# Weighing the values of two groups of heads back to back in the first attention, with three buffers of numerators

## The chip, the cores and the metric

The kernel runs on one core of a Trainium2 chip. The metric is the time of one execution on the device in microseconds (us), as the median of several runs. Times inside an execution come from one profiled execution and count from its first instruction.

The engines are named as in the profile: PE is TensorE (matmuls), PEld its weight loads, ACT is ScalarE, DVE is VectorE, POOL is GpSimd, SP is SyncE, which here only issues DMA transfers. Each engine works through its own queue in order, and semaphores tie them together.

## The reference, cut to what matters

The program has two transformer layers over 16 sequences of 256 tokens with 128 features. The change touches only the attention of the first layer, and the transfers for the experts behind it:

```python
qkv = x @ W_w.T + W_b                                  # x: (16, 256, 128), layer-normed
q, k, v = ...                                          # 16 heads of 8 features each
attn = einsum('bhqd,bhkd->bhqk', q, k) / sqrt(128)
attn = where(causal, -inf, attn) + bias                # a bias for each head and distance
w = softmax(attn, axis=-1)
o = einsum('bhqk,bhkd->bhqd', w, v)
out = o @ proj_w.T + proj_b
y = layernorm(x + out) * ln_g + ln_b
```

After it, each token goes through one of eight experts (128 to 512, gelu, 512 to 128), chosen by a router from the same normed input. The second layer (retention-like attention, top-2 of eight experts and a shared one) follows and is not touched.

## The kernel before, in words

**The unit of work.** There are 16 sequences, called batches b here, and four groups of four heads in each, called quads. The loop over `n` from 0 to 63 (L851) is one step for each quad; `b, g = divmod(n, 4)`. A step takes its four heads x = 0 to 3 in order, and does for each:

- `score` (L697): two matmuls for the head x of the quad `n + 2`, two steps ahead, into one of three banks `p_s`. Only the causal part is computed, so a head has 256 + 128 columns. The operands `a_stacks` are a split of q and k into three bf16 parts, stacked over 72 rows.
- on DVE `row_max` (L1045): adds the bias, negates, takes the minimum of each row (two custom operations and the reading of their accumulators), and writes `high` and `low`, of which there are three sets.
- on POOL `subtract_max` (L1346): subtracts that value for three of the four heads of a quad at once. The fourth head goes through `exponent` (L948) on ACT, two activations.
- `turn` (L707): three transposes of the head x of quad `n` into one of two banks `p_t`. It waits until ACT has read the head two places before (`prob_ok` at least n - 1, counting heads).
- on ACT `numerator` (L955): the exponential, or for the fourth head a copy, of the bank into `prob`, the numerators. It waits for `weighed`, the count of quads whose numerators have been used, at least m - 1 for quad m, as there are two sets of numerators.
- `weigh` (L721): multiplies the values of one quad with its numerators. Its matmuls use 32 columns of the array each, four heads side by side. A quad takes four matmuls of 256 columns (L732) and four of 128 (L736); two quads share a half of the bank `p_o`, the first starting the sums and the second ending them. In every step n from 1 on, `weigh(n - 1)` stands behind the fourth turn (L859), and the last one behind the loop.

**The other work of a batch** stands between the heads, at fixed places (g, x): on PE `project` of batch b + 2 at (0, 2), the transposes of the weighed values `turn_o` at (1, 2) and, normalised, `turn_on` at (2, 2), `project_o` at (3, 1), and `values` of the next batch at (3, 2). On ACT `copy_o` at (1, 0), `first_part` at (1, 1), `second_part` at (2, 2), `copy_ot` at (2, 3), and `read_v` at (3, 3). On DVE halves of `rest` at (1, 3) and (2, 1), `normalise` at (2, 0), `third_part` at (2, 3), `residual` at (3, 2). In the first steps DVE also computes the routing to the experts, two or so small operations for each head.

**The way of the operands.** The three parts of q and k are written out by SP (`spill`, L553, three transfers for a batch) and read back stacked (`stack`, L563, four transfers, two for each half of the heads). For batch b + 2 they are ready for writing at (2, 3) of batch b, and needed by the scores at (2, 0) of batch b + 1.

**SP's order.** After the operands of all batches SP waits for the owners of the expert tiles, and loads the weights of the first four tiles of the experts (`e_load_w`, 514 KB and a bias row spread over the partitions, 64 KB) into `e_ws`, which holds four. It then waits for all scattered tokens and loads the rows of three tiles (`e_load_x`); after these come rows and, once a tile is done, further weights in turn. The tiles of experts begin on PE with `e_turn` (L773), `e_up` (L783) and `e_down` (L800).

No planner is at work: the order on each engine is the order in which the code issues it.

Of the kernel before, what the change touches and what calls it, by code (L numbers as in the profile page):

```python
# [11 lines left out]
ACT = mybir.ActivationFunctionType  # L12
X = mybir.AxisListType.X

P = 128
B, S = 16, 256
# [27 lines left out]
QUAD = 4  # L44
# [77 lines left out]
def wait_if(eng, sem, value):  # L122

    if not isinstance(value, int) or value > 0:
        eng.wait_ge(sem, value)
# [306 lines left out]
def first_half(nc, R, D, f):  # L432

    tag = "a0_"
    quads, args, banks = H // QUAD, 3, 3
    last = B * quads
    subtracted = EXP_FIRST
    e_tiles, e_ahead, C = ROUTED0, AHEAD[0], F0 // P
# [1 line left out]
    with ExitStack() as ctx:  # L440
        sem, sem_m = Sems(nc, ctx), Sems(nc, ctx)

        def sb(name, shape, dt=F32):
            return ctx.enter_context(nc.sbuf_tensor(tag + name, shape, dt))

        def ps(name):
# [8 lines left out]
        high = [f.cos_sin_as_high] + [sb(f"high{r}", [P, QUAD, S]) for r in range(1, args)]  # L455
        top = [sb(f"top{r}", [P, 2, QUAD]) for r in range(args)]
        prob_more = sb("prob_more", [P, 2 * QUAD - 2, S + P])
        prob = [f.w_sh_as_prob + [prob_more[:, x, :] for x in range(QUAD - 2)],
                [prob_more[:, QUAD - 2 + x, :] for x in range(QUAD)]]
        o_raw, o_n, o_t = sb("o_raw", [P, 2, S]), sb("o_n", [P, 2, P]), sb("o_t", [P, S])  # L460
        rden = sb("rden", [P, 2 * H])
        fill = [sb(f"fill{u}", [P, FILLED, XROW]) for u in range(2)]
        e_ws = sb("e_ws", [P, e_ahead * D["W"][0].shape[2]])
        bias_q = f.shared_as_bias
        e_w = [e_ws[:, D["W"][0].shape[2] * r:D["W"][0].shape[2] * (r + 1)] for r in range(e_ahead)]
        e_x_in = [fill[0][:, 2 * r:2 * r + 2, :] for r in range(XRING)]
# [124 lines left out]
        def e_load_x(sp, i):  # L591
            r = i % XRING
            wait_if(sp, s["e_turned"], i - XRING + 1)
            wait_if(sp, s["e_ids_ok"], i - XRING + 1)
            if i == 0:
                sp.wait_ge(fill_sent[0], 16 * len(range(0, FILLS0 + FILLS1, 2)))
            sp.dma_start(e_x_in[r][:, 0:pieces(ORDER0, i), :],
                         D["slots0"][rows_of(ORDER0, i), :].rearrange("(p t) d -> p t d", p=P)
                         ).then_inc(e_x_ready[r], 16)

        @block.sync
        def _(sp):
            load_x(sp, 0)
            load_x(sp, 1)
            sp.dma_start(R.w_qkv[:], D["w_qkv"]).then_inc(s["w_in"], 16)
            sp.dma_start(R.b_qk[:], D["b_qk"]).then_inc(s["w_in"], 16)
            sp.dma_start(R.gate_w[0][:], D["gate_W"]).then_inc(s["w_in"], 16)
            for g in range(2, NG):
                load_x(sp, g)
            sp.dma_start(R.gb[:], wide("gate_b", E)).then_inc(s["c_in"], 16)  # L610
            sp.dma_start(R.b_v[:], D["b_v"]).then_inc(s["c_in"], 16)
            sp.dma_start(R.w_proj[:], D["w_proj"]).then_inc(s["c_in"], 16)
            sp.dma_start(R.b_proj[:], wide("b_proj", P)).then_inc(s["c_in"], 16)
            sp.dma_start(R.ln_g[:], wide("ln_g", P)).then_inc(s["c_in"], 16)
            sp.dma_start(R.ln_b[:], wide("ln_b", P)).then_inc(s["c_in"], 16)
            sp.dma_start(R.gate_w[1][:], D["Wr"]).then_inc(s["c_in"], 16)
            sp.dma_start(R.rb[:], wide("rb", E)).then_inc(s["c_in"], 16)
            for b in range(B):
                spill(sp, b)
                stack(sp, b, 0)  # L620
                stack(sp, b, 1)
                if b == 2:
                    sp.dma_start(R.w_x1[:], D["w_x1"]).then_inc(s["w_x1_in"], 16)
            sp.wait_ge(s["owned"], 1)
            for i in range(e_ahead):
                e_load_w(sp, i)
            sp.wait_ge(R.scattered, 16 * NT)
            for i in range(XRING):
                e_load_x(sp, i)
            for i in range(XRING, e_tiles):  # L630
                e_load_x(sp, i)
                if i > e_ahead:
                    e_load_w(sp, i - 1)
            e_load_w(sp, e_tiles - 1)
            sp.wait_ge(s["w_x1_in"], 16)
            for u in range(2):
                sp.wait_ge(fill_sent[u], 16 * len(range(u, FILLS0 + FILLS1, 2)))
            sp.wait_ge(s["y_ok"], B)
            tables_m(sp)
            sp.wait_ge(s["s_ok"], NT)  # L640
            for r in range(XRING):
                sp.wait_ge(R.arrived[r], landed_all(ORDER0, XRING, r))
            sync_m(sp)
            sync_2(sp)
# [76 lines left out]
        def weigh(pe, m):  # L721
            b, g = divmod(m, quads)
            i2, i1 = divmod(g, 2)
            pe.wait_ge(s["prob_ok"], QUAD * (m + 1))
            if g == 0:
                pe.wait_ge(s["v_ok"], 2 * (b + 1))
                if b < 2:
                    pe.wait_ge(s["ones_ok"], 4)
                wait_if(pe, s["o_raw_ok"], b)

            def early(x, start, stop):
                return pe.matmul(p_o[32 * x:32 * (x + 1), S * i2:S * (i2 + 1)], va[b % 2][:, 0, i1, i2, x, :],  # L732
                                 prob[m % 2][x][:, 0:S], start=start, stop=stop)

            def late(x):
                return pe.matmul(p_o[32 * x:32 * (x + 1), S * i2 + P:S * (i2 + 1)], va[b % 2][:, 1, i1, i2, x, :],  # L736
                                 prob[m % 2][x][:, S:S + P], start=False, stop=False)

            if i1 == 0:
                for x in range(QUAD):  # L740
                    early(x, True, False)
            for x in range(QUAD):
                mm = late(x)
            if i1 == 1:
                for x in range(QUAD):
                    mm = early(x, False, True)
            mm.then_inc(s["weighed"], 1)
# [78 lines left out]
        @block.tensor  # L826
        def _(pe):
            pe.wait_ge(s["flags"], 3)
            keep_warm(pe, WARM_FIRST)
            pe.wait_ge(s["flags"], 6)  # L830
            turn_x(pe, 0)
            turn_x(pe, 1)
            project(pe, 0)
            values(pe, 0)
            for g in range(2, NG):
                turn_x(pe, g)
                if g == 4:
                    project(pe, 1)
                gate(pe, g - 2)
                keep_warm(pe, WARM_GROUP)  # L840
            project_bv(pe)
            gate(pe, NG - 2)
            keep_warm(pe, WARM_LAST)
            gate(pe, NG - 1)
            keep_warm(pe, WARM_LAST)
            for x in range(QUAD):
                score(pe, 0, x)
            project(pe, 2)
            for x in range(QUAD):
                score(pe, 1, x)  # L850
            for n in range(last):  # L851
                b, g = divmod(n, quads)
                for x in range(QUAD):
                    if n + 2 < last:
                        score(pe, n + 2, x)
                    turn(pe, n, x)
                    if n == 0 and x == 1:
                        rank(pe)
                    if n and x == WEIGHED:  # L859
                        weigh(pe, n - 1)  # L860
                    if (g, x) == (0, 2) and 0 < b < B - 2:
                        project(pe, b + 2)
                    if (g, x) == (1, 2) and b:
                        turn_o(pe, b - 1)
                    if (g, x) == (2, 2) and b:
                        turn_on(pe, b - 1)
                    if (g, x) == (3, 1) and b:
                        project_o(pe, b - 1)
                    if (g, x) == (3, 2) and b + 1 < B:
                        values(pe, b + 1)  # L870
            weigh(pe, last - 1)
            e_turn(pe, 0)
            e_turn(pe, 1)
            e_up(pe, 0)
            turn_o(pe, B - 1)
            e_tile(pe, 0)
            turn_on(pe, B - 1)
            e_tile(pe, 1)
            project_o(pe, B - 1)
            for i in range(2, e_tiles):  # L880
                e_tile(pe, i)
            tensor_m(pe)
            tensor_2(pe)
# [71 lines left out]
        def numerator(act, m, x):  # L955
            n = QUAD * m + x
            act.wait_ge(s["turned"], n + 1)
            wait_if(act, s["weighed"], m - 1)
            if x == EXP_FIRST:
                act.activation(prob[m % 2][x], p_t[n % 2][:, 0:S + P], ACT.Copy).then_inc(s["prob_ok"], 1)  # L960
            else:
                act.activation(prob[m % 2][x], p_t[n % 2][:, 0:S + P], ACT.Exp, scale=-1.0).then_inc(s["prob_ok"], 1)  # L962

        def copy_o(act, b):
            act.wait_ge(s["weighed"], quads * (b + 1))
# [1173 lines left out]
```

## Time and profile before

| what | value |
|---|---|
| runs: median (lowest to highest of 3) | 661.69 us (661.42 to 665.27) |
| profiled execution, span | 660.8 us |
| profiled execution, as a run is timed | about 661.7 us, 0.9 around the span |
| PE busy | 602.2 us (91%) |
| PEld busy | 496.5 us (75%) |
| DVE busy | 445.6 us (67%) |
| POOL busy | 425.6 us (64%) |
| ACT busy | 370.7 us (56%) |
| steps of the first attention | about 42 to 286 us |
| tiles of the first experts, from | 286 us |

The span is the time from the first to the last instruction. Busy is the time in which an engine had an instruction in work; PE's instructions overlap each other, so its busy time holds parts in which nothing new is started. The share of the whole span is a mean over stages of very different kinds.

### The profile page before, as it was taken

The numbers are of one execution on the slowest core, as the hardware profiler recorded it, in microseconds if no ns is written. First come the engines' busy times: TensorE is split into PE (matmuls) and PEld (weight loads), VectorE is DVE, ScalarE is ACT, GpSimd is POOL, SyncE is SP. The second block draws the span as 40 slices with busy tenths as digits, with TensorE's granted clock in tenths as the row PEclk, the third lists the DMA queues.
The fourth block names the chain that finished last, engine by engine and source line by source line (L and its number), as shares of the span: only waits on it lengthen the run. The fifth ranks groups of instructions, "written<-read, shape, count | busy, mean of one in ns | idle before, by whom it ended". The sixth has DMA issues, their size and how long they took to land.

```text
span 660.8 us, 15192 instructions
## 1 busy us (share of the span) xinstructions
PE 602.2 (91%) x4762; PEld 496.5 (75%) x4762; DVE 445.6 (67%) x1839; ACT 370.7 (56%) x905; POOL 425.6 (64%) x484
## 2 busy tenths in 40 slices
PE   7987999999999999999999269788999799999996
PEld 4765677777777777689888258777999699999972
DVE  6489877888877778637887394956777244434458
ACT  6654788888888878763334275523555533333322
POOL 8365568868888888826776492467777146666620
PEclk9967999999999999999999755999999799999999
DMA  8534645445554455537778410062111258888357
GB/s 262 160 98 150 203 144 162 149 145 172 166 157 150 156 159 161 184 93 219 235 236 246 144 48 1 1 210 85 55 60 54 72 159 236 263 251 261 100 174 228
DMA packets 67998, 102.57 MB, mean 155 GB/s; under 512 B 9328, under 2 KB 45680, under 8 KB 67920
## 3 DMA queue, kind: packets, MB, share of 16 engines
q1 hardware_dynamic: 58016, 76.81, 39.8%
q0 software_dynamic: 7168, 16.40, 7.0%
q10 hardware_dynamic: 2736, 8.41, 3.2%
q8 instruction: 39, 0.64, 0.4%
q14 instruction: 39, 0.32, 0.2%
HBM read 68.40 MB, written 33.18 MB: 154 GB/s over the span
## 4 chain that ended last, share of the span: by engine, by line
PE 69%; DVE 16%; DMA 5%; issue 3%; POOL 3%; ACT 3%; SPq 0%; DVEq 0%; ACTq 0%; POOLq 0%
PE a_p_s L1655 7%; PE a_p_s L1678 4%; PE a_p_s L704 4%; DMA a_stacks<-parts 4%; PE a_p_o L732 4%; PE a_p_t L717 4%; PE a_p_t L719 3%; PE a_p_t L718 3%; PE a_p_t L1718 3%; PE a_p_misc L1667 2%; PE a_p_qk L1667 2%; PE a_p_t L1655 2%; PE a_p_s L795 2%; PE a_p_o L736 2%; PE a_p_t L810 2%
## 5 line engine op out<-in xcount | busy, mean ns | idle before, releaser
L1054 DVE CUSTOM_DVE_ANT_0 a_high<-a_p_s,f_shared 128x256 f32<-128x256 f32 x168 | 70.5, 420 | 31.5 <-PE a_p_s L705 31.1
L1575 POOL DMA_INDIRECT tok<-a_e_ws,a_stacks x64 | 61.9, 968 | 45.8 <-DVE a_e_ws L1899 33.0
L1350 POOL TENSOR_TENSOR a_high<-a_high,a_top 128x768 f32<-128x768 f32 x42 | 61.8, 1470 | 34.3 <-DVE a_top L1054 34.0
L962 ACT ACTIVATE a_prob_more<-a_p_t 128x384 f32<-128x384 f32 x128 | 63.1, 495 | 30.4 <-PE a_p_t L719 28.7
L704 PE MATMUL a_p_s<-a_stacks 72*128 72x256 bf16 x256 | 72.4, 284 | 8.4 <-DVE a_top L1054 6.2
L1568 POOL DMA_INDIRECT slots<-k_xn,k_pos x64 | 64.9, 1014 | 22.4 <-issue 18.6
L1891 DVE TENSOR_TENSOR a_e_ws<-a_p_s,a_e_ws 128x512 f32<-128x512 f32 (+1 forms) x39 | 25.1, 644 | 65.2 <-ACT a_e_ws L1797 65.2
L1393 POOL DMA_INDIRECT tok<-a_fill,a_e_ids x39 | 38.9, 998 | 30.0 <-DVE a_fill L1281 18.9
L705 PE MATMUL a_p_s<-a_stacks 72*128 72x128 bf16 x256 | 57.0, 223 | 0.0
L1655 PE MATMUL a_p_s<-a_fill,a_stacks 128*128 128x256 f32 (+1 forms) x236 | 54.5, 368 | 0.0
L1350 POOL TENSOR_TENSOR f_cos_sin<-f_cos_sin,a_top 128x768 f32<-128x768 f32 x22 | 32.3, 1469 | 29.7 <-DVE a_top L1054 29.5
L717 PE MATMUL a_p_t<-k_ident,a_low 128*128 128x128 f32 x168 | 48.2, 287 | 0.4 <-ACT f_w_sh L962 0.3
L1054 DVE CUSTOM_DVE_ANT_0 f_cos_sin<-a_p_s,f_shared 128x256 f32<-128x256 f32 x88 | 37.2, 422 | 16.4 <-PE a_p_s L705 16.2
L704 PEld LDWEIGHTS a_p_s<-a_stacks 72*128 72x128 bf16 x256 | 25.6, 100 | 30.1 <-DVE a_top L1054 19.5
L1054 DVE CUSTOM_DVE_ANT_0 a_low<-a_p_s,f_shared 128x128 f32<-128x128 f32 x168 | 47.9, 285 | 0.0
L897 ACT ACTIVATE f_shared<-f_shared 128x512 f32<-128x512 f32 (+1 forms) x46 | 25.2, 565 | 40.3 <-DVE f_shared L1268 40.1
L718 PE MATMUL a_p_t<-k_ident,a_high 128*128 128x128 f32 x168 | 46.4, 276 | 0.0
L719 PE MATMUL a_p_t<-k_ident,a_high 128*128 128x128 f32 x168 | 46.3, 276 | 0.0
L1655 PEld LDWEIGHTS a_p_s<-a_fill,a_stacks 128*128 128x128 f32 x236 | 40.6, 196 | 3.7
L1054 DVE DVE_READ_ACCUMULATOR2_ANT a_top<- 128x1 f32 x512 | 42.3, 83 | 0.0
L962 ACT ACTIVATE f_w_sh<-a_p_t 128x384 f32<-128x384 f32 x64 | 31.3, 491 | 18.5 <-PE a_p_t L719 16.6
L732 PE MATMUL a_p_o<-a_prob_more,a_va 128*32 128x256 f32 x384 | 40.1, 386 | 0.0
(335 smaller groups left out, 1841.7 us busy)
## 6 DMA issues: line engine op xcount, KB each, us to landing
a_stacks<-parts SPq DMA_DIRECT2D x64, 288.0 KB
a_stacks<-in_W SPq DMA_DIRECT2D x39, 384.0 KB, 3.9
a_e_ws<-in_W SPq DMA_DIRECT2D x23, 514.0 KB
slots<-a_fill ACTq DMA_DIRECT2D x19, 432.0 KB, 2.5
parts<-a_part SPq DMA_DIRECT2D x32, 192.0 KB, 2.5
a_stacks<-slots SPq DMA_DIRECT2D x29, 144.0 KB, 3.2
a_fill<-slots SPq DMA_DIRECT2D x19, 144.0 KB, 2.4
k_x<-in_x SPq DMA_DIRECT2D x8, 256.0 KB, 4.5
```

Source lines behind the costliest of these rows:

```text
L704: pe.matmul(p_s[n % banks][:, 0:S], q[:, P:S], k, start=True, stop=True)
L705: pe.matmul(p_s[n % banks][:, S:S + P], q[:, 0:P], k[:, 0:P], start=True, stop=True).then_inc(s["scored"], 1)
L717: pe.transpose(bank[:, 0:P], low[r][:, x, :], R.ident[:])
L718: pe.transpose(bank[:, P:S], high[r][:, x, 0:P], R.ident[:])
L719: pe.transpose(bank[:, S:S + P], high[r][:, x, P:S], R.ident[:]).then_inc(s["turned"], 1)
L732: return pe.matmul(p_o[32 * x:32 * (x + 1), S * i2:S * (i2 + 1)], va[b % 2][:, 0, i1, i2, x, :], prob[m % 2][x][:, 0:S], start=start, stop ...
L962: act.activation(prob[m % 2][x], p_t[n % 2][:, 0:S + P], ACT.Exp, scale=-1.0).then_inc(s["prob_ok"], 1)
L1054: dve.tensor_tensor_reduce(out=out[:, x, :], in0=p_s[n % banks][:, cols], in1=bias_q[:, h, at], scale=-1.0, scalar=3.0e38, op0=ALU.add, op ...
L1350: pool.tensor_tensor(arg[:, 0:subtracted, :], arg[:, 0:subtracted, :], top[r][:, t, 0:subtracted].unsqueeze(2).to_broadcast([P, subtracted ...
L1568: pool.indirect_dma_start(D["slots1"], bass.IndirectOffsetOnAxis(ap=R.pos[n][:, t:t + 1], axis=0), R.xn[:, t, :], None).then_inc(done, 16)
L1575: pool.indirect_dma_start(D["tok1"], bass.IndirectOffsetOnAxis(ap=x_in[r][:, k, P:P + 1].bitcast(I32), axis=0), y_out[r][:, k, :], None).t ...
L1655: mm = pe.matmul(ph[u][c // 2][:, c % 2 * SLOTS:c % 2 * SLOTS + n], w[r][:, c * P:(c + 1) * P], x_t[u][:, 0:n], start=True, stop=True)
```

## The change

There are three sets of numerators in place of two. The third lies in the second half of `e_ws`, where the weights of the expert tiles 2 and 3 land. `weigh` is issued only in even steps, then for two quads in a row, n - 2 and n - 1; behind the loop come the last two. A numerator waits for `weighed` at least m - 2. SP loads the weights of the tiles 0 and 1 where it loaded four, then the rows of three tiles, and then waits for `weighed` at least 63 before it loads the weights of the tiles 2 and 3; the rows of tile 3 and all after them stand behind that.

```diff
-    quads, args, banks = H // QUAD, 3, 3
+    quads, args, banks, probs = H // QUAD, 3, 3, 3
...
+        third = 2 * D["W"][0].shape[2]
+        prob = [f.w_sh_as_prob + [prob_more[:, x, :] for x in range(QUAD - 2)],
+                [prob_more[:, QUAD - 2 + x, :] for x in range(QUAD)],
+                [e_ws[:, third + (S + P) * x:third + (S + P) * (x + 1)] for x in range(QUAD)]]
...
             sp.wait_ge(s["owned"], 1)
-            for i in range(e_ahead):
+            for i in range(2):
                 e_load_w(sp, i)
             sp.wait_ge(R.scattered, 16 * NT)
             for i in range(XRING):
                 e_load_x(sp, i)
+            sp.wait_ge(s["weighed"], last - 1)
+            for i in range(2, e_ahead):
+                e_load_w(sp, i)
             for i in range(XRING, e_tiles):
                 e_load_x(sp, i)
...
-                                 prob[m % 2][x][:, 0:S], start=start, stop=stop)
+                                 prob[m % probs][x][:, 0:S], start=start, stop=stop)
...
-                    if n and x == WEIGHED:
+                    if n and n % 2 == 0 and x == WEIGHED:
+                        weigh(pe, n - 2)
                         weigh(pe, n - 1)
...
+            weigh(pe, last - 2)
             weigh(pe, last - 1)
...
-            wait_if(act, s["weighed"], m - 1)
+            wait_if(act, s["weighed"], m - probs + 1)
```

## Rows read from the trace of the kernel before

**Rows 1.** Busy us of each engine in one stretch (instructions), clock, DMA share, GB/s.
```profile
core 0: us, PE busy (x) PEld busy (x) DVE busy (x) ACT busy (x) POOL busy (x), PEclk, DMA share, GB/s
130.00:160.00 30.00, 29.88 (x333) 22.43 (x326) 23.61 (x141) 24.82 (x64) 24.49 (x25) 1.00 0.50 158
```

**Rows 2.** Timeline of PE, one batch: start us, us, engine line operation out<-in.
```profile
118.72 0.28 PE L704 MATMUL a_p_s<-a_stacks 72*128 72x256 bf16 x1
...
119.23 0.28 PE L704 MATMUL a_p_s<-a_stacks 72*128 72x256 bf16 x1
...
121.72 0.41 PE L732 MATMUL a_p_o<-f_w_sh,a_va 128*32 128x256 f32 x2
...
123.86 0.30 PE L717 MATMUL a_p_t<-k_ident,a_low 128*128 128x128 f32 x1
...
125.67 0.43 PE L736 MATMUL a_p_o<-a_prob_more,a_va 128*32 128x128 f32 x8
...
126.46 0.28 PE L704 MATMUL a_p_s<-a_stacks 72*128 72x256 bf16 x1
...
129.29 0.41 PE L732 MATMUL a_p_o<-f_w_sh,a_va 128*32 128x256 f32 x2
...
130.08 0.28 PE L704 MATMUL a_p_s<-a_stacks 72*128 72x256 bf16 x1
...
130.26 0.28 PE L717 MATMUL a_p_t<-k_ident,a_low 128*128 128x128 f32 x1
...
130.85 0.30 PE L717 MATMUL a_p_t<-k_ident,a_low 128*128 128x128 f32 x1
...
131.43 0.30 PE L717 MATMUL a_p_t<-k_ident,a_low 128*128 128x128 f32 x1
...
132.00 0.44 PE L763 MATMUL a_p_misc<-k_ident,a_o_n 128*128 128x128 f32 x2
...
132.87 0.43 PE L736 MATMUL a_p_o<-a_prob_more,a_va 128*32 128x128 f32 x8
...
133.66 0.28 PE L704 MATMUL a_p_s<-a_stacks 72*128 72x256 bf16 x1
```

**Rows 3.** Timeline of ACT in the same batch, with idle time before where there was any.
```profile
121.95 0.48 ACT L960 ACTIVATE a_prob_more<-a_p_t 128x384 f32<-128x384 f32 x1
122.33 0.44 ACT L944 ACTIVATE a_va<-a_p_qk 128x128 f32<-128x128 f32 x2
...
127.17 0.49 ACT L962 ACTIVATE a_prob_more<-a_p_t 128x384 f32<-128x384 f32 x1 [0.90 <-PE a_p_t L719]
...
128.40 0.85 ACT L928 ACTIVATE a_part<-a_p_qk,k_b_qk 128x256 bf16<-128x256 f32 x2
129.12 0.52 ACT L962 ACTIVATE a_prob_more<-a_p_t 128x384 f32<-128x384 f32 x1
129.49 0.55 ACT L952 ACTIVATE a_high<-a_high,a_top 128x256 f32<-128x256 f32 x1
...
130.18 0.53 ACT L960 ACTIVATE a_prob_more<-a_p_t 128x384 f32<-128x384 f32 x1
130.79 1.10 ACT L962 ACTIVATE f_w_sh<-a_p_t 128x384 f32<-128x384 f32 x2
```

**Rows 4.** Timeline of PE at the end of the stage: the last two weighings.
```profile
284.43 0.41 PE L732 MATMUL a_p_o<-f_w_sh,a_va 128*32 128x256 f32 x2
...
285.87 0.44 PE L780 MATMUL a_p_qk<-k_ident,a_fill 128*128 128x128 f32 x2
```

**Rows 5.** Waits of PE's weight loads, whole span: us in total, times, longest.
```profile
PEld a_p_o L732 <- issue: 5.4, 31, 0.3
```

**Rows 6.** Timeline of SP: the writing of one batch's operands.
```profile
119.68 1.46 SPq L561 DMA_DIRECT2D parts<-a_part  x3
```

**Rows 7.** Waits of PE's weight loads for transfers, whole span.
```profile
PEld a_p_s L704 <- DMA a_stacks<-parts: 3.7, 7, 0.9
```

**Rows 8.** DMA issues: size of one, median us from issue to landing.
```profile
a_stacks<-in_W SPq DMA_DIRECT2D x39, 384.0 KB, 3.9
```

**Rows 9.** Timeline of PE: the first matmuls of expert tile 2.
```profile
293.60 1.89 PE L795 MATMUL a_p_s<-a_high,a_e_ws 128*128 128x256 f32 x8
```

More of the change, by code:

```diff
@@ L457, in first_half @@
         prob_more = sb("prob_more", [P, 2 * QUAD - 2, S + P])
-        prob = [f.w_sh_as_prob + [prob_more[:, x, :] for x in range(QUAD - 2)],
-                [prob_more[:, QUAD - 2 + x, :] for x in range(QUAD)]]
         o_raw, o_n, o_t = sb("o_raw", [P, 2, S]), sb("o_n", [P, 2, P]), sb("o_t", [P, S])
@@ L732, in early @@
                 return pe.matmul(p_o[32 * x:32 * (x + 1), S * i2:S * (i2 + 1)], va[b % 2][:, 0, i1, i2, x, :],
-                                 prob[m % 2][x][:, 0:S], start=start, stop=stop)
+                                 prob[m % probs][x][:, 0:S], start=start, stop=stop)
             def late(x):
                 return pe.matmul(p_o[32 * x:32 * (x + 1), S * i2 + P:S * (i2 + 1)], va[b % 2][:, 1, i1, i2, x, :],
-                                 prob[m % 2][x][:, S:S + P], start=False, stop=False)
+                                 prob[m % probs][x][:, S:S + P], start=False, stop=False)
             if i1 == 0:
@@ L957, in numerator @@
             act.wait_ge(s["turned"], n + 1)
-            wait_if(act, s["weighed"], m - 1)
+            wait_if(act, s["weighed"], m - probs + 1)
             if x == EXP_FIRST:
-                act.activation(prob[m % 2][x], p_t[n % 2][:, 0:S + P], ACT.Copy).then_inc(s["prob_ok"], 1)
+                act.activation(prob[m % probs][x], p_t[n % 2][:, 0:S + P], ACT.Copy).then_inc(s["prob_ok"], 1)
             else:
-                act.activation(prob[m % 2][x], p_t[n % 2][:, 0:S + P], ACT.Exp, scale=-1.0).then_inc(s["prob_ok"], 1)
+                act.activation(prob[m % probs][x], p_t[n % 2][:, 0:S + P], ACT.Exp, scale=-1.0).then_inc(s["prob_ok"], 1)
         def copy_o(act, b):
```

## The prediction

> **What bounds the kernel now.** I began with the busy time by stretches. In the steady part of the first attention TensorE is busy for 29.9 of 30 us at full granted clock, ScalarE for 24.8, VectorE for 23.6 and GpSimd for 24.5 [rows 1]. That looks like a stage that TensorE sets, with room on the others. But a matmul's record covers its own latency, so a full row does not say that TensorE never stands. I therefore read one batch in order of time, first on TensorE [rows 2], then on ScalarE [rows 3].
>
> A batch has four steps (g = 0 to 3). I cut it into stretch A (steps 1 and 2: 126.46 to 133.66, 7.20 us) and stretch B (steps 3 and 0: 118.72 to 126.46, 7.74 us); together 14.94 us [rows 2]. A head issued without a wait costs TensorE 0.51 us (118.72 to 119.23), its first turn starting 0.18 after its score (130.08 to 130.26). Every step ends with a weighing: 125.67 to 126.46 and 129.29 to 130.08, 0.79 us each [rows 2].
>
> The reader should see in rows 3 that ScalarE does not rest between 127.17 and 130.79: numerator, copy of the weighed values, numerator, first part of the next batch (128.40), numerator (129.12), the two exponents (129.49), numerator (130.18). No row there carries an idle time. A turn needs the numerator two heads back, because two banks hold the turned arguments: the numerator of 130.18 takes 0.53, ends at 130.71, and the turn of the head after next starts at 130.85, 0.14 later [rows 2, 3]. So the second head of step 2 is released by ScalarE, and the weighing at 129.29 lies beside that work. It costs nothing where it stands. That is the fact on which I decide.
>
> **The change: less work for TensorE.** Two weighings already stand back to back, at the very end of the stage: from 284.43 to the transposes at 285.87, 1.44 us [rows 4]. Apart they take 1.58, so a pair saves 0.14. Before a lone weighing the weight load is idle 0.17 us on average (5.4 us over 31) [rows 5]; one of two such entries goes, of which I take 0.10, between 0 and 0.17. That makes 0.24 a pair (0.14 to 0.31). There are 31 new pairs, so TensorE is spared 7.4 us (4.3 to 9.6).
>
> The Trainium skill, in "TensorEngine Tiling (Array Packing)", section "Key Properties", says that changing the tiling mode drains the engine. The weighing uses 32 columns at a time and its neighbours 128, and row 284.43 against the lone ones agrees with it; by that rule alone the change is a gain of the size of the first rival below.
>
> **Stretch A without its inner weighing.** Offsets count from its first score (126.46 = 0). Until the weighing at 2.83 nothing is changed. The score of step 2 then starts at 2.73 instead of 3.62. Its turn waits for the numerator of 129.12, which takes 0.52: 129.78, offset 3.32 (before 3.80). The next turn waits for the numerator of 130.18, and so starts at 4.39, exactly as before: the 0.88 us that the weighing took have become a wait. ScalarE reaches step 2's first numerator at 4.09 (0.37 after 3.72, as from 129.12 to 129.49) instead of 4.33; it ends 0.55 later at 4.64, and allows the third turn from 4.78. TensorE's own pace gives 4.39 + 0.51 = 4.90 (before 4.97, the row of 131.43). Turning the normalised values waited for VectorE until 132.00 (5.54), 1.92 after the step's score; now it can start at 5.23, since 2.73 + 1.92 is 4.65. From there to the weighing 0.87 stay, so the pair starts at 6.10 and, with 1.44, ends at 7.54. Before: 7.20. **Plus 0.34 us.**
>
> **Stretch B.** The weighing at 121.72 (offset 3.00) goes. The score of step 0 starts at 2.90, its turn at 3.08, and the arguments are turned 0.53 later (127.17 less the turn at 126.64), at 3.61. ScalarE is then on the values of 122.33, two copies with 0.44 busy, and takes the new numerator at about 4.0. It allows the third turn at 4.0 + 0.49 + 0.14 = 4.63, against 123.86, or 5.14: 0.51 earlier. All behind it keeps its distances: the pair starts at 6.95 - 0.51 = 6.44 and ends at 7.88. Before: 7.74. **Plus 0.14 us.**
>
> So a batch grows by 0.48 to 15.42 us: each stretch ends with 1.44 us of weighing in place of 0.79, 1.30 more in the open, and taking out the inner ones brings what follows forward by only 0.31 and 0.51. Batches 1 to 13 have all this work; half of batch 1 is laden with routing on VectorE, and 14 and 15 lack the projections or the scores and give waiting heads less to wait for. 12.5 x 0.48 = **+6.0 us**.
>
> **Waits for the stacked scores' operands.** SyncE sends the parts at 119.68 and the score of step 2 needs them back at 130.08, 10.40 us later [rows 2, 6]. Seven times they came late, 3.7 us idle in total [rows 7], of which about 0.2 each is the ordinary gap behind a weighing: 2.3 us lost. With the new order that score is asked for earlier in the stretch, but it may come until about 3.3 without delaying anything, since the turns behind it wait for ScalarE. The sending lies at offset 8.1 of stretch A (119.68 less 111.52, the start of the stretch before 118.72), so 15.42 + 3.3 - 8.1 = 10.6 us are there, 0.2 more. Five of the seven still lose, less: I take **-1.0 us** (0 to -2.3).
>
> **Weights of experts 2 and 3.** They leave the attention and wait on SyncE for the first weighing of the last pair, about 285.3. Queued behind them are the rows of tile 3 and later. The nearest transfer, 384 KB, lands after 3.9 us [rows 8]; 514 KB by that is 5.2, so 290.5 for the first, and its tile starts at 293.60 [rows 9]. If the two ran strictly one after the other, the second and tile 3's rows would be there near 295.7, 2.1 late. I take 0 (0 to +2.1), since the two transfers may overlap and the second is wanted a tile later.
>
> **Edits at no cost.** The third set of numerators lies in memory that these weights leave free. A numerator now waits for the weighing three steps back, which the pair before it has completed whenever the step begins. The first weighing of a batch waits for the copy of the values before, done long ahead. GpSimd subtracts two steps ahead, and is idle for 5.5 of 30 us [rows 1]; if that cover were gone, each step would wait for it. VectorE has 6.4 us of 30 free.
>
> **Sum:** +6.0 - 1.0 + 0 = +5.0, bounds +3.7 (all the lateness regained) to +8.1 (none of it, and the weights late). The profiled execution spans 660.8 us, 0.9 below the median of 661.69 (the rest lies around the span). 660.8 + 5.0 is 665.8 in span, **666.6** as the runs are timed.
>
> **Rival 1: TensorE is the bound.** Its row is full and every us spared comes back: 661.7 - 7.4 = 654.3. It decides if the second turn of step 2 starts before offset 4.39, at 3.8 say. For it: 29.9 of 30 us. Against it: the 0.14 between a numerator's end and that turn. The Trainium skill, "Perfetto Trace Analysis", section "Identifying the Most-Contended Engine", has one optimise the engine of highest occupancy first, with the caution that TensorE's busy share is a poor measure; by the first half this rival comes true, and rows 2 and 3 side with the caution. Chance 0.07.
>
> **Rival 2: nothing measurable.** The three sets give ScalarE more freedom than I think, or the gap of 0.14 shrinks, and the loss of 0.48 a batch falls to between -0.1 and 0.2. 659.5 to 664. Chance 0.18.
>
> **Rival 3: the transfers take over.** The operands come late in most batches because they are asked for earlier, with none of the 2.3 us recovered and 2 more lost, and the experts' weights are 2.1 late: 661.7 + 6.0 + 4.1 = 671.8, from 669 up. For it: the lateness of 0.9 in rows 7. Chance 0.10.
>
> **Rival 4: the change does not pair as it says**, because a wait for numerators splits the pair. The first weighing of a pair needs numerators a whole step old, the second those of the step before, complete before this step's last turn. Then 1.58 instead of 1.44: +1.8 more, 668.4. Chance 0.03.
>
> **Numbers.** My forecast, slower by 2.5 to 7 us, has 0.62. The range 660.5 to 669.8 takes in the bounds of the sum and most of rivals 2 and 4, and leaves out rival 1 and most of rival 3. A change of 1% (6.6 us) is what a measurement of this kernel can tell from none: faster 0.06, within 0.77, slower 0.17 (rivals 3 and 4, and the upper end of the sum).
>
> **What would show it.** In the changed profile stretches A and B should last 7.54 and 7.88 us; the second turn of step 2 should follow a numerator's end by 0.14; ScalarE should be idle for over 0.5 us beside each pair; a pair should take 1.44 us; the expert stage should keep its length. A period under 14.9 us would make the forecast wrong in its main step, one above 15.6 would point to rival 3.

## The result, and the profile after

The changed kernel takes 667.74 us (664.97 to 672.76 over 4 runs), the kernel before 661.56. The ratio, estimated from all runs of both, is 1.0111, 95% interval 1.0066 to 1.0155; the medians alone give 1.0093. It is slower, by about what was forecast (666.6). A second measurement gave 1.0108 (1.0056 to 1.0160). Its profiled execution spans 663.2 us, 2.4 more than before; the other three executions of this measurement spanned 665.7 to 671.0, so this one was the shortest. Why the trace shows less than the runs comes below.

First the stretch of the attention that answers [rows 1], busy time by windows (columns as there):

```profile
130.00:160.00 30.00, 28.44 (x320) 22.33 (x319) 23.76 (x140) 23.58 (x61) 23.82 (x24) 1.00 0.49 153
```

TensorE was busy for 29.88 of 30 us and is now for 28.44, at the same full clock. An engine that gets less work and then stands idle for 1.5 us in 30 was not what set the pace.

Next the timeline of TensorE in one batch, which answers [rows 2]. Stretch A begins at 127.10, stretch B at 134.59; line 709 is the score, 722 the first turn, 768 the turning of the normalised values, 737 and 741 the weighing. A bracket is idle time before the row, and what ended it:

```profile
127.10 0.28 PE L709 MATMUL a_p_s<-a_stacks 72*128 72x256 bf16 x1
...
130.42 0.30 PE L722 MATMUL a_p_t<-k_ident,a_low 128*128 128x128 f32 x1 [0.25 <-ACT a_prob_more L969]
...
131.49 0.30 PE L722 MATMUL a_p_t<-k_ident,a_low 128*128 128x128 f32 x1 [0.38 <-ACT a_prob_more L967]
...
132.34 0.38 PE L768 MATMUL a_p_misc<-k_ident,a_o_n 128*128 128x128 f32 x2
...
133.15 0.64 PE L737 MATMUL a_p_o<-a_e_ws,a_va 128*32 128x256 f32 x8
...
134.59 0.28 PE L709 MATMUL a_p_s<-a_stacks 72*128 72x256 bf16 x1
...
139.16 0.30 PE L722 MATMUL a_p_t<-k_ident,f_decay 128*128 128x128 f32 x1
...
140.98 0.64 PE L737 MATMUL a_p_o<-a_prob_more,a_va 128*32 128x256 f32 x8
...
142.42 0.28 PE L709 MATMUL a_p_s<-a_stacks 72*128 72x256 bf16 x1
```

The reader should look at the two brackets: where the inner weighing stood, TensorE now waits for ScalarE. The second turn of step 2 starts at 131.49 - 127.10 = 4.39 us, the offset at which it started before [rows 2]: up to there, nothing of the 0.88 us taken out was gained. Behind it some is: the third turn starts at 4.91, against 4.97 before, and the pair at 6.05, where the weighing that closed the stretch stood at 6.41.

ScalarE in stretch A, which answers [rows 3] (line 969 is the numerator, 974 the copy of the weighed values, 935 the first part, 959 the exponents, 967 the fourth head):

```profile
127.81 0.49 ACT L969 ACTIVATE f_w_sh<-a_p_t 128x384 f32<-128x384 f32 x1 [1.55 <-PE a_p_t L724]
128.20 0.59 ACT L974 ACTIVATE a_o_raw<-a_p_o 128x512 f32<-128x512 f32 x1
...
129.04 0.85 ACT L935 ACTIVATE a_part<-a_p_qk,k_b_qk 128x256 bf16<-128x256 f32 x2
129.76 0.52 ACT L969 ACTIVATE a_prob_more<-a_p_t 128x384 f32<-128x384 f32 x1
130.13 0.55 ACT L959 ACTIVATE a_high<-a_high,a_top 128x256 f32<-128x256 f32 x1
130.53 0.44 ACT L959 ACTIVATE a_low<-a_low,a_top 128x128 f32<-128x128 f32 x1
130.82 0.53 ACT L967 ACTIVATE a_prob_more<-a_p_t 128x384 f32<-128x384 f32 x1
131.19 0.54 ACT L969 ACTIVATE a_prob_more<-a_p_t 128x384 f32<-128x384 f32 x1
```

From 127.81 to 131.19 ScalarE never rests. Ahead of it stands an idle time of 1.55 us (0.90 before): beside the pair ScalarE has nothing to do, since it has read what was turned, and the next turn stands behind the pair on TensorE.

A second difference is in the experts. SyncE at the start of their stage, then TensorE's turning of tile 3, after and before:

```profile
289.03 0.35 SPq L590 DMA_DIRECT2D a_e_ws<-in_W  x1
...
291.02 0.34 SPq L590 DMA_DIRECT2D a_e_ws<-in_W  x1
...
291.98 1.32 SPq L599 DMA_DIRECT2D a_fill<-slots  x3
```
```profile
297.31 0.44 PE L785 MATMUL a_p_qk<-k_ident,a_fill 128*128 128x128 f32 x2 [0.81 <-DMA a_fill<-slots]
```
```profile
293.38 0.38 PE L780 MATMUL a_p_qk<-k_ident,a_fill 128*128 128x128 f32 x2
```

The rows are issued at 291.98, behind two sets of weights, and used 5.3 us later, after a wait of 0.8. The turning of tile 3 starts 8.49 us after the stage's first turning (288.82), where it was 7.51 before (285.87 to 293.38): 1.0 us later. The stage from its first turning to its last matmul, by the instructions of these lines (count, shortest, median and longest duration in ns, first and last start; lines 780 and 810 before, 785 and 815 after):

```profile
L780 PE MATMUL a_p_qk<-k_ident,a_fill x39: 272/273/327, 285.9 to 358.9; 128*128 128x128 f32 x39
L810 PE MATMUL a_p_t<-a_e_ws,f_shared x160: 272/275/348, 291.4 to 366.9; 128*128 128x128 f32 x160
```
```profile
L785 PE MATMUL a_p_qk<-k_ident,a_fill x39: 272/273/333, 288.8 to 363.7; 128*128 128x128 f32 x39
L815 PE MATMUL a_p_t<-a_e_ws,f_shared x160: 272/276/348, 294.3 to 371.7; 128*128 128x128 f32 x160
```

Before, the stage starts at 285.9 and lasts 81.0 us; after, it starts at 288.8 and lasts 82.9. So at its start the changed kernel is 2.9 us behind and at its end 4.8. Of the 1.9 us in between, 1.0 stands ahead of tile 3's turning. The other 0.9 lies behind it, and the experiments show below that a stage varies by that much without the change.

The span is only 2.4 longer because the rest of the program, which the change does not touch, was quicker in this execution: from the last matmul above to the end it took 293.9 us before (366.9 to 660.8) and 291.5 after (371.7 to 663.2). Part of that is the second layer's attention, 92.5 us at a granted clock of 0.99 of full speed, against 94.7 at 0.97 before; its experts were 2 us quicker too, and the work ahead of it 2 us slower (windows of the kernel before, then of the changed one):

```profile
429.20:523.90 94.70, 86.80 (x529) 78.22 (x529) 60.77 (x119) 42.65 (x133) 65.73 (x68) 0.97 0.28 94
```
```profile
436.00:528.50 92.50, 86.20 (x531) 77.57 (x530) 60.46 (x117) 42.54 (x133) 65.73 (x68) 0.99 0.28 94
```

### The profile page after: what moved, and what is told of

Its sections match the earlier page's. It is cut to its first block, busy times and chain, and to the rows that moved or that the text cites. A ratio compares the mean times of both kernels' runs of the same rounds, so it can differ in the third digit from the quotient of the medians.

```text
span 663.2 us, 15188 instructions
## 1 busy us (share of the span) xinstructions
PE 595.5 (90%) x4762; PEld 498.0 (75%) x4762; DVE 449.6 (68%) x1839; ACT 367.4 (55%) x905; POOL 424.9 (64%) x484
## 4 chain that ended last, share of the span: by engine, by line
PE 67%; DVE 14%; ACT 7%; issue 5%; DMA 3%; POOL 3%; SPq 0%; DVEq 0%; ACTq 0%; POOLq 0%
PE a_p_s L1662 7%; PE a_p_t L722 4%; PE a_p_o L737 4%; PE a_p_s L1685 4%; PE a_p_s L709 3%; PE a_p_t L724 3%; PE a_p_t L723 3%; PE a_p_misc L1674 2%; PE a_p_qk L1674 2%; PE a_p_t L1662 2%; PE a_p_t L1725 2%; PE a_p_o L741 2%; PE a_p_t L815 2%; PE a_p_s L800 2%; PE a_p_s L1623 2%
## 5 line engine op out<-in xcount | busy, mean ns | idle before, releaser
L969 ACT ACTIVATE a_prob_more<-a_p_t 128x384 f32<-128x384 f32 x85 | 42.1, 497 | 22.5 <-PE a_p_t L724 22.3
L1662 PE MATMUL a_p_s<-a_fill,a_stacks 128*128 128x256 f32 (+1 forms) x236 | 52.8, 360 | 0.0
L969 ACT ACTIVATE a_e_ws<-a_p_t 128x384 f32<-128x384 f32 x63 | 31.2, 498 | 16.8 <-PE a_p_t L724 16.6
L722 PEld LDWEIGHTS a_p_t<-k_ident,a_low 128*128 128x128 f32 x168 | 23.8, 141 | 17.1 <-issue 10.7
```

Of the source, the lines that this page charges most:

```text
L722: pe.transpose(bank[:, 0:P], low[r][:, x, :], R.ident[:])
L969: act.activation(prob[m % probs][x], p_t[n % 2][:, 0:S + P], ACT.Exp, scale=-1.0).then_inc(s["prob_ok"], 1)
L1662: mm = pe.matmul(ph[u][c // 2][:, c % 2 * SLOTS:c % 2 * SLOTS + n], w[r][:, c * P:(c + 1) * P], x_t[u][:, 0:n], start=True, stop=True)
```

## The experiments

**The changed kernel again** (no edit).

> The changed kernel once more, for a second trace and an interval. My theory (ScalarE sets the pace inside each stretch of two steps, so the weighings were hidden and now stand in the open): period of a batch in the attention 15.32 us again, against 14.93, and a time 0.5 to 1.1% above the kernel before. If the first trace was an accident of one execution, the period falls back below 15.

Ratio 1.0108 (1.0056 to 1.0160), span 667.1. The undisturbed stretches A took 7.50 us, all stretches B 7.83 or 7.84. The stages:

```profile
L785 PE MATMUL a_p_qk<-k_ident,a_fill x39: 272/273/329, 290.3 to 365.2; 128*128 128x128 f32 x39
L815 PE MATMUL a_p_t<-a_e_ws,f_shared x160: 272/275/348, 295.8 to 373.2; 128*128 128x128 f32 x160
```
```profile
435.60:530.30 94.70, 86.78 (x530) 78.21 (x528) 60.81 (x119) 42.72 (x133) 65.75 (x68) 0.97 0.28 94
```

The attention now ends 4.4 us later than before, the expert stage again lasts 82.9, and the second layer's attention 94.7 at 0.97, as in the kernel before. The sum, 6.3 us, is the difference of the spans (667.1 less 660.8) and close to what the runs say. So the quicker second layer of the first trace does not come with the change. Here the turning of tile 3 waits 0.4 us for its rows, and starts 8.07 us into the stage.

**Inner weighings left out of the kernel before.**

> The kernel before with the weighings of the even quads left out altogether, those that stand inside the stretches of two steps (half of the weighed values are missing; each weighing left starts its own sums, and the unused columns of the values hold ones so that all stays finite). My theory: what is left out was mostly hidden beside ScalarE's numerators, so stretch B (from the first score of step 3 to the first score of step 1) goes from 7.74 to about 7.23 us, not further, and stretch A from 7.20 to about 6.9, if the operands are not late. Rival (TensorE is the bound): each stretch loses the whole 0.88 us, so B 6.86 and A 6.32.

The main lines of the edit; besides them each weighing that is left starts its own sums, as the expectation says.

```diff
-                    if n and x == WEIGHED:
+                    if n and n % 2 == 0 and x == WEIGHED:
                         weigh(pe, n - 1)
...
-            mm.then_inc(s["weighed"], 1)
+            mm.then_inc(s["weighed"], 2)
...
-            wait_if(act, s["weighed"], m - 1)
+            wait_if(act, s["weighed"], (m - 1) // 2 * 2)
```

The starts of stretch A and B, of B again, and of the next A, on TensorE's timeline:

```profile
122.21 0.28 PE L704 MATMUL a_p_s<-a_stacks 72*128 72x256 bf16 x1
...
129.06 0.28 PE L704 MATMUL a_p_s<-a_stacks 72*128 72x256 bf16 x1
...
158.34 0.28 PE L704 MATMUL a_p_s<-a_stacks 72*128 72x256 bf16 x1
...
165.51 0.28 PE L704 MATMUL a_p_s<-a_stacks 72*128 72x256 bf16 x1
```

Stretch A takes 6.85 us (6.9 expected, 6.32 if TensorE were the bound) and stretch B 7.17 (7.23 against 6.86). Of the 0.88 us of a lone weighing (0.79, and an estimated 0.1 of entering it), leaving it out brings 0.35 in A and 0.57 in B. The remainder, 0.53 and 0.31, was hidden beside other engines' work. This is the most direct proof of the forecast's main step, on the kernel before itself. It also shows that the weighing was hidden in part only, where the forecast's text says that it costs nothing.

**Thin numerators, changed kernel and kernel before.** The same cut in both:

```diff
+            wide = S + P if m < 4 else P
...
-                act.activation(prob[m % probs][x], p_t[n % 2][:, 0:S + P], ACT.Exp, scale=-1.0)...
+                act.activation(prob[m % probs][x][:, 0:wide], p_t[n % 2][:, 0:wide], ACT.Exp, scale=-1.0)...
```

> The changed kernel with the numerators of ScalarE cut to 128 of 384 columns from the second batch on (two thirds of the numerators are left out; the old ones are used again). To be read beside the kernel before with the same cut. My theory: with ScalarE's part shortened by some 0.2 us a head, the pair's loss vanishes: period about 14.5 us, the same as the kernel before with this cut or up to 0.2 less. Rival (the pairs cost by themselves, through the third set or the bank of the sums, whatever ScalarE does): the period stays 0.4 us above that of the kernel before with the cut.

> The kernel before with the numerators of ScalarE cut to 128 of 384 columns from the second batch on (two thirds of the numerators are left out), the partner of the changed kernel with the same cut, whose undisturbed stretches took 7.07 (A) and 7.31 us (B), 14.38 together. My theory: without ScalarE's full numerators the pair's loss is gone, so this kernel takes 14.4 to 14.6 us a batch, no less than its partner. Rival (pairs cost by themselves): this one is again 0.4 us shorter, 14.0.

TensorE's timeline at the start of stretch A, the start of stretch B and its end. With the pairs:

```profile
155.83 0.28 PE L709 MATMUL a_p_s<-a_stacks 72*128 72x256 bf16 x1
...
162.91 0.28 PE L709 MATMUL a_p_s<-a_stacks 72*128 72x256 bf16 x1
...
170.22 0.28 PE L709 MATMUL a_p_s<-a_stacks 72*128 72x256 bf16 x1
```

With single weighings:

```profile
158.72 0.28 PE L704 MATMUL a_p_s<-a_stacks 72*128 72x256 bf16 x1
...
165.70 0.28 PE L704 MATMUL a_p_s<-a_stacks 72*128 72x256 bf16 x1
...
173.24 0.28 PE L704 MATMUL a_p_s<-a_stacks 72*128 72x256 bf16 x1
```

Pairs: 7.08 + 7.31 = 14.39. Single: 6.98 + 7.54 = 14.52. With full numerators pairs cost 0.39 us a batch (15.32 against 14.93); with thin ones they save 0.13. The gain is all in B (0.23); A is still 0.10 longer with pairs. So the pair is no dearer by itself, and what made it lose is ScalarE's part of the loop. These are stretches without a late transfer; most stretches A of both kernels had one, and their whole times (663.69 and 665.19, one run each) say nothing finer.

**First part moved beside the pair** (changed kernel).

```diff
+                    if (g, x) == (0, 3) and 0 < b < B - 2:
+                        first_part(act, b + 2)
...
-                    if (g, x) == (1, 1) and 0 < b < B - 2:
-                        first_part(act, b + 2)
```

> The changed kernel with one ScalarE operation moved: the first part of batch b + 2 (two activations, 0.72 us from start to next start) goes from behind the second numerator of step 1, in stretch A, to behind the last numerator of step 0, beside the pair of weighings, where ScalarE is idle. My theory (stretch A lasts as long as ScalarE's chain in it): stretch A falls from 7.49 to 7.3 us or below (0.72 leaves the chain, but the chain from turn to numerator to the turn two heads on then limits), stretch B stays 7.83, period about 15.1. Rival (TensorE's own work, or waits for transfers, set stretch A): 7.49 stays.

```profile
126.29 0.28 PE L709 MATMUL a_p_s<-a_stacks 72*128 72x256 bf16 x1
...
133.58 0.28 PE L709 MATMUL a_p_s<-a_stacks 72*128 72x256 bf16 x1
...
141.41 0.28 PE L709 MATMUL a_p_s<-a_stacks 72*128 72x256 bf16 x1
```

Stretch A 7.29, stretch B 7.83: nothing of TensorE's work was touched, and A shrank by 0.20 as expected. The time is that of the kernel before, ratio 0.9992 (0.9958 to 1.0026). Against the 1.0108 of the changed kernel that is nearly 8 us regained. The step of 0.2 us a batch explains 2.6 of them, and batches 2 to 13 took 180.5 us in this trace, 2.6 to 2.9 less than in the two of the changed kernel; the rest is open. Not one stretch A of batches 2 to 13 was lengthened by a late transfer.

**The same move in the kernel before.**

> The kernel before with the same ScalarE operation moved from step 1 to the end of step 0, single weighings kept. My theory: there the weighing inside stretch A already hides ScalarE's extra work only in part: the second turn of step 2 waits for ScalarE, so moving 0.72 us away frees it, but the weighing that then stands open takes the place; stretch A 7.20 stays within 0.1, B 7.74 stays, time within 0.3%. Rival (ScalarE's load alone decides, also with single weighings): stretch A falls by 0.2 or more, as it did with the pairs.

```profile
155.99 0.28 PE L704 MATMUL a_p_s<-a_stacks 72*128 72x256 bf16 x1
...
163.18 0.28 PE L704 MATMUL a_p_s<-a_stacks 72*128 72x256 bf16 x1
...
170.92 0.28 PE L704 MATMUL a_p_s<-a_stacks 72*128 72x256 bf16 x1
```

Stretch A 7.19, stretch B 7.74: unchanged, where the rival had at least 0.2 off. With single weighings this load of ScalarE's did not decide. The likely reason is that the weighing in the middle gives ScalarE time to catch up, which no run shows by itself. The ratio is 0.9964 (0.9929 to 0.9998), at the edge of its interval; as no undisturbed stretch is shorter, I don't claim a gain.

This trace shows one thing more. SyncE's order is the old one here, and still the expert stage takes 82.2 us, where the one trace of the kernel before has 81.0:

```profile
L780 PE MATMUL a_p_qk<-k_ident,a_fill x39: 272/273/328, 285.6 to 359.8; 128*128 128x128 f32 x39
L810 PE MATMUL a_p_t<-a_e_ws,f_shared x160: 272/275/348, 291.1 to 367.8; 128*128 128x128 f32 x160
```

The turning of tile 3 starts 7.51 us into it, as in the kernel before, so all of the 1.2 us stands behind that point. TensorE's waits for ScalarE's copies of the turned rows (ahead of lines 795 and 800) add up to 2.3 us here, 0.8 before, and 2.1 in the changed kernel. So a stage length by itself does not measure what SyncE's order costs; the start of tile 3 does.

**Three sets of numerators, single weighings.** The changed kernel with `weigh(pe, n - 1)` in every step again.

> The kernel before with the three sets of numerators and SyncE's new order, but with one weighing in every step as before. My theory (the third set by itself neither helps nor hurts, as no numerator waited for a weighing): stretches 7.20 and 7.74 us, as before. Rival (numerators written into the memory of the weights, or the looser wait, change ScalarE's pace): both stretches differ by more than 0.05.

```profile
159.85 0.28 PE L709 MATMUL a_p_s<-a_stacks 72*128 72x256 bf16 x1
...
167.05 0.28 PE L709 MATMUL a_p_s<-a_stacks 72*128 72x256 bf16 x1
...
174.79 0.28 PE L709 MATMUL a_p_s<-a_stacks 72*128 72x256 bf16 x1
```

7.20 and 7.74: the third set is free in the attention. Its single run of 670.54 decides nothing; its execution holds a late transfer of 2.5 us in batch 14 and others of up to 1.2.

**The late weights alone.**

```diff
-            for i in range(e_ahead):
+            for i in range(2):
                 e_load_w(sp, i)
...
+            sp.wait_ge(s["weighed"], last - 1)
+            for i in range(2, e_ahead):
+                e_load_w(sp, i)
```

> The kernel before with one part of the change alone: SyncE loads the weights of the expert tiles 2 and 3 only after the last weighing but one and ahead of the rows of tile 3. Seen in the changed kernel's trace: the turning of tile 3 waits 0.8 us for its rows, and the expert stage grows by about 1.9 us. Theory A (this part costs something of its own): attention period 14.93 unchanged, expert stage (its first transposes to its last matmuls, 81 us before) longer by 1 to 2 us, time +0.15 to +0.3%. Rival B (my forecast's step: no cost): stage unchanged, time within 0.1%.

```profile
L783 PE MATMUL a_p_qk<-k_ident,a_fill x39: 272/273/328, 284.9 to 359.3; 128*128 128x128 f32 x39
L813 PE MATMUL a_p_t<-a_e_ws,f_shared x160: 272/275/347, 290.4 to 367.3; 128*128 128x128 f32 x160
```
```profile
293.35 0.44 PE L783 MATMUL a_p_qk<-k_ident,a_fill 128*128 128x128 f32 x2 [0.74 <-DMA a_fill<-slots]
```

Tile 3's turning waits 0.7 us for its rows and starts 8.42 us into the stage (from 284.93), 0.9 later than before. The stage takes 82.4 us against 81.0, but the other 0.5 is within what stages differ by with the old order, as the trace above shows. The attention does not change (undisturbed stretches 7.19 and 7.74). The ratio of times is 1.0024 (0.9986 to 1.0061), too coarse to show either.

**Rows between the weights** (changed kernel): weights of tile 2, rows of tile 3, weights of tile 3.

```diff
             sp.wait_ge(s["weighed"], last - 1)
-            for i in range(2, e_ahead):
-                e_load_w(sp, i)
+            e_load_w(sp, 2)
+            e_load_x(sp, XRING)
+            e_load_w(sp, 3)
```

> The changed kernel with SyncE's order changed at one place: behind the wait for the weighings it loads the weights of tile 2, then the rows of tile 3, then the weights of tile 3. Theory A (the expert stage grew because the rows of tile 3 queue behind two sets of weights, 1.16 MB): the wait of 0.8 us before the turning of tile 3 goes, and the stage, 82.9 us in the changed kernel and 81.0 before, comes down by 0.8 to 1.9 us. Rival B (the weights themselves come late): the stage stays at 82.9 or the wait moves to the weights.

```profile
291.65 0.44 PE L787 MATMUL a_p_qk<-k_ident,a_fill 128*128 128x128 f32 x2
...
299.02 0.38 PE L787 MATMUL a_p_qk<-k_ident,a_fill 128*128 128x128 f32 x2
```

The turning of tile 3 no longer waits and starts 7.37 us into the stage, where the changed kernel has 8.49 and 8.07. So the place of the rows in SyncE's queue is what delayed tile 3. The stage takes 81.5 us, 1.4 less than in the changed kernel, of which only the part up to tile 3 is shown to come from the order. The whole ratio, 1.0094 (1.0057 to 1.0131), can't be told from the changed kernel's.

**Both moves together.**

> The changed kernel with both moves: the first part of batch b + 2 on ScalarE beside the pair of weighings, and the rows of tile 3 between the weights of tiles 2 and 3. My theory: stretches 7.29 and 7.83 us, expert stage about 81.5 us, and so a time within 0.3% of the kernel before: the period of 15.12 is still 0.19 above 14.93, and part of that is given back by operands that come late less often. It beats the kernel before only if late operands cost that one more than 2.5 us in most executions. Rival (the two moves do not add, as one wait takes the other's place): time 0.5% or more above before.

Ratio 1.0023 (0.9984 to 1.0063). Stretches 7.29 and 7.83, expert stage 82.0 us, tile 3's turning at 7.51. The rival's 0.5% lies inside the interval, so it is not excluded. The two moves take back most of the loss, but not measurably more than the first one alone (0.9992). No version with pairs beats the kernel before, as was expected from 15.12 against 14.93.

## Why the prediction was right, point by point, and where not

- **TensorE's share of busy time does not bound the stage: right.** The second turn of step 2 was put at 4.39 and came at 4.39; the first at 3.32, and came at 130.42 - 127.10 = 3.32. The third was put at 4.90 (4.91), the normalised values at 5.23 (5.24), the pair at 6.10 (6.05), the end of A at 7.54 (7.49). In stretch B: third turn 4.63 (4.57), pair 6.44 (6.39), end 7.88 (7.83). The error in A lies between the turning of the normalised values and the pair: 0.81 us (132.34 to 133.15), where 0.87 was carried over from the kernel before. The one in B lies ahead of the third turn: ScalarE takes the numerator at 138.51, offset 3.92, which was put at about 4.0.
- **"It costs nothing where it stands": too strong.** With the inner weighings left out the stretches shrank by 0.35 and 0.57 us of 0.88. The forecast's own sum had used 0.31 and 0.51, and so did not suffer from the sentence.
- **A batch grows by 0.48: slightly too much.** It grew by 15.32 - 14.93 = 0.39, in A 0.29 (0.34 forecast) and in B 0.09 (0.14).
- **A pair takes 1.44: right**, 133.15 to 134.59.
- **Late operands give back 1.0: right in kind, somewhat more in size.** In the first trace of the changed kernel the waits are 2.7 us in 6, against 3.7 in 7 [rows 7]:

```profile
PEld a_p_s L709 <- DMA a_stacks<-parts: 2.7, 6, 1.0
```

  These waits overstate what is lost, as a late score can be hidden behind turns that wait for ScalarE. The lengths of stretches A say it directly. In batches 2 to 13 of the kernel before four are longer than 7.20 (7.61, 7.51, 7.83, 7.44), 1.6 us in all; of the changed kernel one is (7.92), 0.4 us, and none in its second trace. So 1.2 and 1.6 us came back. Three more kernels with single weighings and full numerators lost 1.7 to 3.0 us there, three more with pairs 0 to 0.5.
- **The attention as a whole**: +6.0 - 1.0 = +5.0 forecast; +2.9 and +4.4 in the two traces of the changed kernel against the one of before. Batches 2 to 13, from the first score of their first stretch A to that of batch 14's, took 180.0 us before (80.93 to 260.89), 183.4 and 183.1 after: +3.5 and +3.2, which is the 0.39 a batch less what the operands gave back. The rest lies at both ends of the stage, and the traces differ there.
- **Weights of experts 2 and 3, taken at 0: the step that failed.** The rows of tile 3, queued behind the weights, came late: its turning started 1.0 and 0.6 us later in the stage with the whole change, 0.9 later with this part alone, and on time again with the rows between the weights. I had looked at when the weights were needed, and had given the upper bound (+2.1) for the rows queued behind them, but took the lower one. The stage as a whole measured +1.9 and +1.4, but it varies by 1.2 with the old order too, so what exceeds 1.0 is not shown to be the change's.
- **The line of 1%.** The forecast gave 0.77 to a result within it. The ratio of 1.0111 lies above it and the quotient of the medians, 1.0093, below; the interval holds both sides, so the runs do not decide it.
- **The sum** has a small slip: 661.7 + 5.0 is 666.7, not 666.6. Its two misses, a term for the weights that was too small and a growth of the batch that was too large, partly cancel, which is luck.
- **The rivals.** TensorE as the bound (654.3) is excluded by the interval and by the stretches with the inner weighings left out. "Nothing measurable" (up to 664) falls with both intervals, and with 0.39 us a batch where it allowed 0.2. The transfers did not take over: late ones cost less than before. The pair was not split: 1.44 us.

The rule of the Trainium skill that changing the tiling mode drains the engine ("TensorEngine Tiling (Array Packing)", section "Key Properties") agrees with the traces in its direction: two weighings in a row took 1.44 us against 1.58 apart, and with thin numerators pairs save 0.13 us a batch. How much of that is the drain no run here shows. It is not what decides while ScalarE sets the pace.

## What to carry to other kernels

Work that stands on an engine while another is the slower one is partly free there (0.31 to 0.53 of 0.88 us here), and collecting it elsewhere can make it dear: before moving it, find the next instruction behind it that waits for another engine, and ask what time that one would start without it. If the answer is "hardly earlier", bundling is likely to lose. When a buffer is borrowed from a prefetch, price not only the delayed transfer, but everything that stands behind it in the same queue.

## What I had not expected

Executions of one kernel scatter by 1% and more here (the kernel before from 657.0 to 669.4 us), while an undisturbed stretch of the attention repeats to 0.01 us. What differs between the traces are late operand transfers, from 0 to 2.5 us each, the expert stage (81.0 and 82.2 us with the same order on SyncE), and the second layer, whose attention took about 92 us at clock 0.99 in the first trace of the changed kernel and in the one with the first part moved beside the pair, and 94.7 at 0.97 in the second trace and in the kernel before. What makes it take one or the other is open. For a change of this size the lengths of stretches in the trace settle within one run what the whole time settles only over many.
